# Token setup with single-sided tables: third table and V copied across the partition halves by DMA, turns per group, no drain at the read-back

## What was changed

1. **One-sided tables.** The phase table's column `phase` becomes a quarter turn on the real half and zero on the imaginary half, and is added in all 21 multiples. One sine per group then gives the cosine on partitions 0 to 63 and the sine on 64 to 127, all in one table `ROT`. The absolute values and cosines go. The groups are worked in the order 2, 0, 1.
2. **Turns in integers.** The rounding of the phase of groups 0 and 1 (six VectorE operations) is replaced by two products written as int32 and two shifts. `AL` and `BE` move to PSUM bank 7.
3. **U alone is computed** (three passes instead of six). `V` is `U` with the partition halves exchanged, made by four DMAs from SyncE, each of 64 partitions, in two parts (`SWAPS`: h 0 to 63, then 64 to 255; 128 and 384 KB each). `B2` is made from `B1` in the same way. GpSimd multiplies only `B1`, in the same two parts, with a magnitude table that has the powers outermost. It does so as soon as the sine of group 2 is there.
4. **Magnitudes of groups 0 and 1** are applied in two passes (`mag_first` for chunk 0's columns, `mag` for the rest), together 3584 columns instead of 7168.
5. **`tables(n)`** copies halves of 64 partitions: two copies for the real parts, two each for `wi` and `zi` in even chunks, two for `im` in odd ones. The real parts on partitions 0 to 63 go to both halves of PSUM bank 7 or 4. The imaginary parts on 64 to 127 go to both halves too, negated for 64 to 127: to PSUM bank 6 for VectorE (`wi`), and to SBUF (`IM_ZW`) for GpSimd (`zi`, `im`). GpSimd now waits for them in each chunk.
6. **TensorE** starts `WB` only after `mag`, followed by three idle products instead of nine. Its eviction is awaited before chunk 1.
7. **`pool.drain()`** behind the read-back of the slots is taken out.

The diff, cut to its core:

```diff
+        ROT, U, V = cut(big, 4 * Q, G3), cut(big, 7 * Q, Q), cut(big, 8 * Q, Q)
+        IM_ZW, B1, B2 = cut(big, R2, 2 * Q), ROT[:, 2 * Q:3 * Q], cut(big, R2 + 2 * Q, Q)
+        ZI, WI_ = (IM_ZW[:, k * Q:(k + 1) * Q] for k in range(2))
...
+        MAG_B, CR, CI = cut(big, 0, AW - 1, H), cut(big, 3 * Q, Q), cut(big, R2 + 9 * Q, Q)
+        MAG_ZW = PS.rearrange("p b x -> p (b x)")[:, 0:2 * H * (AW - 1)].rearrange("p (g h a) -> p g h a", g=2, a=AW - 1)
+        RE_BANK, IM_BANK, WARM, WB_BANK = (7, 4), 6, 5, 3
+        AL, BE = PS[:, RE_BANK[0], 0:H], PS[:, RE_BANK[0], H:2 * H]
...
+        SWAPS = ((0, 2 * HC), (2 * HC, H))
...
-        GROUPS = range(3)
+        GROUPS = (2, 0, 1)
...
+        R = S_
+        TURNS = BASE.bitcast(I32)
+        TURN_Z, TURN_W, TURN_B = (TURNS[:, k * H:(k + 1) * H] for k in range(3))
         X3, X4, X5 = SA[10], SA[11], SA[15]
-        AL, BE = SH, CH
...
-            sp.wait_ge(set_v.sem, set_v.at("V"))
+            halves = ((slice(0, HALF), slice(HALF, P)), (slice(HALF, P), slice(0, HALF)))
+            for x, (h0, h1) in enumerate(SWAPS):
+                sp.wait_ge(set_g.sem, set_g.at("mag2" + "ab"[x]))
+                for to, at in halves:
+                    sp.dma_start(by_8(B2)[to, h0:h1], by_8(B1)[at, h0:h1]).then_inc(s_b2[x], 16)
+            sp.wait_ge(set_v.sem, set_v.at("U"))
+            for x, (h0, h1) in enumerate(SWAPS):
+                for to, at in halves:
+                    sp.dma_start(hc(V)[to, h0:h1], hc(U)[at, h0:h1]).then_inc(s_v[x], 16)
...
+                last = act.activation(MAG_ZW[:, :, :, j - 1], RHOB[:, 0:2 * H].rearrange("p (g h) -> p g h", g=2), ACT.Exp, scale=float(j))
...
+                last = act.activation(MAG_B[:, j - 1, :], RHO, ACT.Exp, scale=float(j))
...
-            act.wait_ge(set_v.sem, set_v.at("fw"))
...
-                    out = by_8(group(TURN, g))[:, :, j]
-                    if g == 2:
-                        last = act.activation(out.bitcast(I32), R, ACT.Identity, scale=float(j) * TURN_STEPS, bias=ec("phase"))
-                    else:
-                        last = act.activation(out.bitcast(I32), (RZ, RW)[g], ACT.Copy, scale=float(j) * TURN_STEPS)
+                    last = act.activation(by_8(group(TURN, g).bitcast(I32))[:, :, j], TURNS[:, g * H:(g + 1) * H], ACT.Identity,
+                                          scale=float(j) / 2**WRAP, bias=ec("phase"))
                 last.then_inc(set_a.now(f"t{g}"), 1)
-            firsts_done(act)
             for g in GROUPS:
-                kt, turn, sin, cos = (powers(group(x, g)) for x in (KT, TURN, SIN, COS))
-                act.wait_ge(set_v.sem, set_v.at(f"kt{g}"))
-                act.activation(sin, kt.bitcast(I32), ACT.Sin, scale=(-2 if g == 2 else 2) * SIN_PI / WHOLE_TURN).then_inc(set_a.now(f"sin{g}"), 1)
-                act.activation(turn, kt.bitcast(I32), ACT.Abs).then_inc(set_a.now(f"abs{g}"), 1)
-                act.wait_ge(set_a.sem, set_a.at(f"abs{g}"))
-                act.activation(cos, turn, ACT.Sin, scale=-2 * SIN_PI / WHOLE_TURN, bias=ec("half_pi")).then_inc(set_a.now(f"cos{g}"), 1)
+                act.wait_ge(set_v.sem, set_v.at(f"wrap{g}"))
+                act.activation(powers(group(ROT, g)), powers(group(KT, g)).bitcast(I32), ACT.Sin, scale=2 * SIN_PI / WHOLE_TURN).then_inc(
+                    set_a.now(f"sin{g}"), 1)
 
...
-                act.activation(PS[:, 4 + n % 2, :].rearrange("p (g x) -> p g x", g=2),
-                               COS.rearrange("p (g x) -> p g x", g=3)[:, 0:2, n * HC * 8:(n + 1) * HC * 8], ACT.Copy).then_inc(
-                    tok_t.now(f"zw_{n}"), 1)
+                for half in range(2):
+                    last = act.activation(bank(RE_BANK[n % 2], half, 2), turned(ROT, n, 0, 0, 2), ACT.Copy)
+                last.then_inc(tok_t.now(f"re_{n}"), 1)
+                if n == 0:
+                    act.wait_ge(set_v.sem, set_v.at("mag"))
                 if n % 2 == 0:
+                    for half in range(2):
+                        last = act.activation(bank(IM_BANK, half, 1), turned(ROT, n, 1, 1, 2), ACT.Copy, scale=(1.0, -1.0)[half])
+                    last.then_inc(tok_t.now(f"wi_{n}"), 1)
+                groups = 2 - (n + 1) % 2
+                for half in range(2):
+                    last = act.activation(turned(IM_ZW, n, half, 0, groups), turned(ROT, n, 1, 0, groups), ACT.Copy, scale=(1.0, -1.0)[half])
+                last.then_inc(tok_t.now(("zi" if n % 2 == 0 else "im") + f"_{n}"), 1)
+
...
+            act.wait_ge(set_v.sem, set_v.at("mag_first"))
+            tables(0)
             act.wait_ge(wb_p.sem, wb_p.at("wb"))
-            act.activation(WB, PS[:, 7, :].rearrange("p (a d) -> p a d", a=AW), ACT.Copy).then_inc(wb_a.now("wb"), 1)
-            act.wait_ge(set_v.sem, set_v.at("cos1"))
-            tables(0)
+            act.activation(WB, PS[:, WB_BANK, :].rearrange("p (a d) -> p a d", a=AW), ACT.Copy).then_inc(wb_a.now("wb"), 1)
             tables(1)
...
-            pool.wait_ge(set_v.sem, set_v.at("V"))
-            pool.wait_ge(set_a.sem, set_a.at("cos2"))
-            pool.tensor_tensor(powers(B1), powers(B1), powers(MAG_B), ALU.mult).then_inc(set_g.now("cos2"), 1)
-            pool.tensor_tensor(powers(B2), powers(B2), powers(MAG_B), ALU.mult).then_inc(set_g.now("sin2"), 1)
-            pool.wait_ge(set_v.sem, set_v.at("cos1"))
-            pool.wait_ge(set_g.sem, set_g.at("sin2"))
+            pool.wait_ge(set_a.sem, set_a.at("sin2"))
+            for x, (h0, h1) in enumerate(SWAPS):
+                b1 = powers(B1)[:, h0:h1]
+                pool.tensor_tensor(b1, b1, MAG_B[:, :, h0:h1].rearrange("p a h -> p h a"), ALU.mult).then_inc(set_g.now("mag2" + "ab"[x]), 1)
...
+                if n == 0:
+                    pool.wait_ge(s_v[0], 32)
+                    pool.wait_ge(s_b2[0], 32)
+                if n == 2:
+                    pool.wait_ge(s_v[1], 32)
+                    pool.wait_ge(s_b2[1], 32)
+                pool.wait_ge(tok_t.sem, tok_t.at(("zi" if u == 0 else "im") + f"_{n}"))
...
+            def wrap(g):
+                act_done(f"t{g}")
+                v.tensor_scalar(powers(group(KT, g)).bitcast(I32), powers(group(TURN, g)).bitcast(I32), WRAP, None, ALU.logical_shift_left).then_inc(
+                    set_v.now(f"wrap{g}"), 1)
...
-            for k, out, by in (("z", RZ, 64.0), ("w", RW, 8.0)):
-                own()
-                v.tensor_scalar(KS, R, by, MAGIC, ALU.mult, ALU.add).then_inc(set_v.now("n" + k), 1)
-                own()
-                v.tensor_scalar(KS, KS, MAGIC, None, ALU.subtract).then_inc(set_v.now("m" + k), 1)
-                own()
-                v.scalar_tensor_tensor(out, R, by, KS, ALU.mult, ALU.subtract).then_inc(set_v.now("f" + k), 1)
+            own()
+            v.tensor_scalar(TURN_B, R, WHOLE_TURN, None, ALU.mult).then_inc(set_v.now("turn_b"), 1)
+            v.tensor_scalar(TURN_W, R, -WHOLE_TURN, None, ALU.mult).then_inc(set_v.now("turn_w"), 1)
+            own()
+            v.tensor_scalar(TURN_Z, TURN_B, 6, None, ALU.logical_shift_left).then_inc(set_v.now("frac_z"), 1)
+            v.tensor_scalar(TURN_W, TURN_W, 3, None, ALU.logical_shift_left).then_inc(set_v.now("frac_w"), 1)
...
+            wrap(2)
...
+            wrap(0)
+            wrap(1)
...
-            v.tensor_tensor(hc(U), hc(CR), over(AL), ALU.mult).then_inc(set_v.now("A1"), 1)
-            v.tensor_tensor(hc(V), hc(CR), over(BE), ALU.mult).then_inc(set_v.now("A2"), 1)
-            own()
-            v.tensor_tensor(hc(CR), hc(CI), over(BE), ALU.mult).then_inc(set_v.now("B1"), 1)
-            own()
-            v.tensor_tensor(U, U, CR, ALU.add).then_inc(set_v.now("U"), 1)
-            v.tensor_tensor(hc(CI), hc(CI), over(AL), ALU.mult).then_inc(set_v.now("B2"), 1)
-            own()
-            v.tensor_tensor(V, V, CI, ALU.subtract).then_inc(set_v.now("V"), 1)
-            act_done("mag_zw")
-            for g in range(2):
-                sin, cos, mag = powers(group(SIN, g)), powers(group(COS, g)), MAG_ZW[:, g * H:(g + 1) * H, :]
-                act_done(f"cos{g}")
-                v.tensor_tensor(sin, sin, mag, ALU.mult).then_inc(set_v.now(f"sin{g}"), 1)
-                v.tensor_tensor(cos, cos, mag, ALU.mult).then_inc(set_v.now(f"cos{g}"), 1)
-            own()
-            dve.wait_ge(set_g.sem, set_g.at("sin2"))
+            v.tensor_tensor(hc(U), hc(CR), over(AL), ALU.mult).then_inc(set_v.now("A"), 1)
+            v.tensor_tensor(hc(CI), hc(CI), over(BE), ALU.mult).then_inc(set_v.now("B"), 1)
+            own()
+            v.tensor_tensor(U, U, CI, ALU.add).then_inc(set_v.now("U"), 1)
+            act_done("sin1")
+            for name, h0, h1 in (("mag_first", 0, HC), ("mag", HC, H)):
+                rot = ROT[:, 0:2 * Q].rearrange("p (g h a) -> p g h a", g=2, a=AW)[:, :, h0:h1, 1:AW]
+                v.tensor_tensor(rot, rot, MAG_ZW[:, :, h0:h1, :], ALU.mult).then_inc(set_v.now(name), 1)
```

(17 more changed lines are left out.)

62 lines of the change are left out of this document (23 added, 39 removed).

## The computation

```python
h = _L0_tok_ref(x, log_dt, log_w_real, w_imag, 512)       # tokens: a long convolution kernel
h = jnp.concatenate([h, txt], axis=1)
h = h + _L0_attn_ref(_layernorm(h), ...)                  # latent attention
h = h + _L0_ffn_ref(_layernorm(h), ...)                   # shared MLP and 8 routed experts, top 2
...
dt = jnp.exp(log_dt);  w = -jnp.exp(log_w_real) + 1j * w_imag
dtA = w * dt[:, None]                                     # H = 256 by N = 64
Cm = Cc * (jnp.exp(dtA) - 1.0) / w                        # 8 batches of Cc
K = jnp.einsum('chn,hnl->chl', Cm, jnp.exp(dtA[:, :, None] * jnp.arange(L)))   # L = 512
return 2 * K.real
```

## The kernel as it stood

| what | us |
|---|---|
| median of 3 runs | 843.73 |
| lowest and highest | 843.35, 846.97 |
| the profiled execution | 849.2 |
| its span, first to last instruction | 847.5 |

### Profiler output for the unedited kernel

The page is one execution under the profiler, slowest core; times in us unless marked ns, Lnnn a source line. Parts: engine busy times, 40 slices in busy tenths (PEclk is TensorE's granted clock), DMA queues, the critical chain, the costliest instruction groups (busy, mean ns, idle before and its releaser), DMA issues.

```text
span 847.5 us, 19001 instructions
## 1 busy us (share of the span) xinstructions
PE 752.2 (89%) x6735; PEld 469.3 (55%) x6736; DVE 500.9 (59%) x929; ACT 305.0 (36%) x578; POOL 349.8 (41%) x366
## 2 busy tenths in 40 slices
PE   0059998888999999999997978999999999999995
PEld 0059996654455555564553534655656566566652
DVE  7998747587883766767842523554444444444443
ACT  6934325244224261543322312333232232322321
POOL 2087644151480130300166742545554454554433
PEclk9999999899999999999999999999999999999998
DMA  5022145045344051977432539798867767667654
GB/s 216 0 76 72 49 146 170 26 100 125 94 109 102 27 165 38 193 204 192 92 104 52 145 79 174 164 156 136 149 124 136 138 126 145 133 127 147 116 97 62
DMA packets 126894, 99.74 MB, mean 118 GB/s; under 512 B 95888, under 2 KB 96016, under 8 KB 126320
## 3 DMA queue, kind: packets, MB, share of 16 engines
q1 hardware_dynamic: 99344, 43.64, 23.3%
q0 software_dynamic: 14240, 30.06, 18.4%
q10 hardware_dynamic: 13248, 25.17, 10.8%
HBM read 48.46 MB, written 28.15 MB: 90 GB/s over the span
## 4 chain that ended last, share of the span: by engine, by line
PE 67%; DVE 10%; POOL 7%; DMA 6%; issue 6%; ACT 2%; another core or an unknown queue 1%; SPq 1%; POOLq 0%; DVEq 0%; ACTq 0%
PE PS L2200 10%; PE PS L2202 10%; PE PS L2201 10%; PE PS L648 7%; PE PS L1145 6%; PE PS L1147 6%; PE PS L1146 6%; POOL slots_dram L1755 5%; PE PS L805 2%; DMA out_dram<-work 2%; PE PS L2223 2%; DMA big<-big 2%; DVE big L1505 1%; DMA big<-x_dram,work 1%; DVE work L1510 1%
## 5 line engine op out<-in xcount | busy, mean ns | idle before, releaser
L2200 PE MATMUL PS<-big,work 128*128 x493 | 165.2, 335 | 4.3 <-DMA work<-big 2.0
L2202 PE MATMUL PS<-big,work 128*128 x493 | 165.0, 335 | 0.0
L2201 PE MATMUL PS<-big,work 128*128 x493 | 165.0, 335 | 0.0
L2372 POOL DMA_INDIRECT out_dram<-work x55 | 88.1, 1602 | 111.2 <-DMA out_dram<-work 74.3
L2265 ACT ACTIVATE work<-PS 128x768 f16<-128x768 f16 x55 | 44.6, 810 | 164.2 <-PE PS L2223 102.8
L2314 DVE SCALAR_TENSOR_TENSOR work<-work 128x352 f16<-128x352 f32 x55 | 32.2, 585 | 92.6 <-ACT work L2272 92.6
L1755 POOL DMA_INDIRECT slots_dram<-work x48 | 48.3, 1006 | 85.6 <-DVE work L2116 61.4
L2356 POOL DMA_INDIRECT big<-x_dram,work x55 | 55.6, 1010 | 46.1 <-POOL work L2353 46.1
L2200 PEld LDWEIGHTS PS<-big,work 128*128 128x128 f16 x493 | 48.2, 98 | 39.0 <-issue 5.8
L2202 PEld LDWEIGHTS PS<-big,work 128*128 128x128 f16 x493 | 48.2, 98 | 35.9 <-issue 0.3
L2201 PEld LDWEIGHTS PS<-big,work 128*128 128x128 f16 x493 | 48.2, 98 | 33.3
(11 more groups left out here) (288 smaller groups left out, 1653.1 us busy)
## 6 DMA issues: line engine op xcount, KB each, us to landing
big<-in_weights ACTq DMA_DIRECT2D x33, 272.0 KB, 3.4
work<-in_weights ACTq DMA_DIRECT2D x31, 272.0 KB
work<-in_shared ACTq DMA_DIRECT2D x28, 256.0 KB, 2.9
x_dram<-big SPq DMA_DIRECT2D x24, 256.0 KB, 2.4
out_dram<-big SPq DMA_DIRECT2D x24, 256.0 KB, 4.5
big<-in_par SPq DMA_DIRECT2D x1, 1185.0 KB, 10.9
big<-in_c_real SPq DMA_DIRECT2D x1, 1024.0 KB, 6.1
big<-in_c_imag SPq DMA_DIRECT2D x1, 1024.0 KB, 8.1
```

What stands on the lines that cost most here:

```text
L2200: pe.matmul(out, x_high, w_high, start=start, stop=False)
L2201: pe.matmul(out, x_high, w_low, start=False, stop=False)
L2202: return pe.matmul(out, x_low, w_high, start=False, stop=stop)
L2372: pool.indirect_dma_start(out_d, bass.IndirectOffsetOnAxis(ap=S_NUM[u][:, 0:1], axis=0), YO[u], None, compute_op=ALU.add).then_inc(s_add[u ...
```

## On the chip

The edit saved 1.5% of the run time.

| kernel | runs | median us | lowest and highest |
|---|---|---|---|
| before | 4 | 845.35 | 843.35, 848.21 |
| after | 4 | 830.38 | 825.12, 835.92 |
| after, profiled execution | 1 | 835.92 (span 834.1) | |

The ratio is 0.9851, with a 95% interval of 0.9805 to 0.9896: faster by 1.5%. The forecast was 829.6, with a range of 826.5 to 836.5. The medians differ by 15.0 and 14.2 us, where 14.1 was forecast. The four runs of after lie 11 us apart, and the profiled one is the slowest. Much of what follows is about that spread.

A forecast was written before the change was run, and what follows sets the result against it. TensorE sets the pace wherever it has operands, so time is won only at its waits in the setup and the read-back. Setup 9.9 and read-back 4.2 off the 843.73 median gave 829.6 us, range 826.5 to 836.5.

The forecast's parts named there:

- Setup, VectorE up to the wraps: Setup before the first U pass: VectorE's savings gain zero, since ScalarE's 21 turns still start at 19.71.
- Setup, VectorE behind the wraps: Setup from U passes to P1: fewer passes and magnitude columns put P1 at 42.3, 11.5 us earlier.
- The copies: Setup DMAs exchanging halves for V and B2: V's first part lands at 41.8, in time for GpSimd at 43.8.
- the cover: Slack between the landing of V's first part and GpSimd's need at 43.8: 2 us, 0.4 at the worst.
- GpSimd next: Setup, ahead of chunk 1: GpSimd needs 11.3 us from 43.8, so chunk 1 is ready at 55.1.
- The wait of 1.6 us: TensorE's wait ahead of chunk 1: chunk 0 finishes at 53.5, GpSimd's products are ready at 55.1.
- Setup in sum: Whole setup: chunk 1 begins at 55.1 instead of 65.0, a gain of 9.9 us, bounds 7.9 and 11.5.
- Read-back: 2.5 for the drain: Behind the slots' read-back: removing the drain moves gathers and tile 2 forward 2.5 us, bounds 0 to 3.2.
- The seven semaphore waits: Waits between the read-back's landing and the next copy, taken as already met, so costing nothing.
- Read-back: 1.7 for the clock: Routed tile 2: shorter idle ahead of it avoids a half-level clock stretch of 3.4 us, gaining 1.7 us.
- The rivals: Drain not the wait 0.25; copies late 0.12; more of the start kept 0.08; no effect 0.05; clock 0.02.
- The clock turns it over: Chunks: TensorE kept at 1.2 GHz, 7.6 us more per chunk, 850.9 at three chunks; chance 0.02.

The follow-up runs named there:

- the strided magnitudes: The changed kernel with group 2's magnitudes written with the powers innermost again (every eighth element); 833.41 us, one run.
- the nine idle products: The changed kernel with nine idle products ahead of chunk 0 instead of three; 828.39 us, one run.
- the run without the drain: The kernel before with only the drain behind the read-back taken out; 837.81 us (ten runs), ratio 0.9955.
- both groups: First runs and a repeat of the unaltered changed kernel, each against the kernel before: 830.38 against 845.35 us, and 827.33 against 841.49.
- both parts awaited: The changed kernel with GpSimd's first product waiting for both parts of the V and B2 copies, not the first alone; 827.84 us, one run.
- GpSimd's magnitude behind U: The changed kernel with GpSimd applying group 2's magnitude only after VectorE's last U pass; 836.79 us, one run.

## Afterwards

### Why the prediction was right, point by point

- **Setup, VectorE up to the wraps: "zero".** Wrong by 1.2 us. The step that failed is "they start at 19.71 whatever VectorE saves, because the load of the sine table stands at 17.70". It took the seven exponentials ahead of that load over at their old 0.49 us each. Their output had become contiguous, and they took 0.32: 1.2 us for the seven. The rest of the 1.8 us is an earlier start of the exponentials, 13.61 against 14.24. The kernel with the old writes shows how much of it counted: the U pass began 0.85 later, and chunk 1 0.38 later. VectorE's own sum, last wrap at 30.1, came out at 29.2.
- **Setup, VectorE behind the wraps.** Forecast 10.7 us from the U pass to P1, measured 41.45 - 30.39 = 11.06. The 0.4 us is the add beside GpSimd.
- **The copies.** In time, as forecast, and the cover was needed: one part later would have cost 2.5 us. It would have cost them at chunk 0 already, which the forecast had left out. V's first part was issued at 37.7 and 38.2, and each of its two DMAs landed 3.9 us after its issue, the second at 42.1: near my 41.8, and 1.2 us ahead of GpSimd's start at 43.27. The later landing, near 43, that was estimated from the Trainium skill ("SBUF — State Buffer", "Can I just issue two DMAs to hit both halves?") did not come. Over 39 to 40 us, when such copies alone were moving, the trace has 250 GB/s, more than the 196 GB/s for 64 partitions that the prediction reckoned with there; the measurement decides.
- **GpSimd next.** Right in kind and nearly in size: 11.3 us from the first G2 to the end of chunk 1's, forecast 11.3, and the nine idle products show that TensorE had slack. The wait of 1.6 us was 0.44 and 1.05 in the two profiles of after, as chunk 0 ran slowly for 2.6 and 1.3 us. I had costed that slowness at nothing because this wait would take it in. That is what happened.
- **Setup in sum:** 9.9 forecast, 10.5 measured.
- **Read-back: 2.5 for the drain.** Too small: 3.2, the upper bound that I had. The seven semaphore waits that I took as met were met. That is the price at the copy and at tile 0. For the time of the whole kernel there is only the 3.8 us of the run without the drain, whose interval is 0.7 to 6.9.
- **Read-back: 1.7 for the clock.** This step failed. It rested on one profile, in which a gap of 2.01 us had left the clock alone and one of 3.85 had not. In after the clock fell behind a gap of 2.74 us at tile 0, and stood at 0.68 for 496 to 500. The low stretch moved to another tile and did not go. Nor does the length of the gap decide: at gaps of 2.6 to 3.3 us ahead of the same tile the clock stayed at 1.00 in four profiles, one of them with the same 2.74 us, and fell in six. And the gap of 3.85 at tile 2 was, as far as the profiles tell, the mark of an execution in which TensorE came late. The sum of both terms, 4.2, is near the 3.8 measured for the drain alone, by two errors of opposite sign.
- **The rivals.** None came true. "The clock turns it over" was right that the clock could eat much of the gain and wrong about the place: not in the chunks but in the attention, some 8 us between the two profiles of after, and a low mean clock in 4 of 22 runs. The kernel before has such runs too: 5 of its 50 beside the experiments have a mean clock of 0.972 to 0.975, at 847.3 to 849.2 us. So it hardly moves the ratio, and it makes a single profile a poor measure.
- **The profile against the median.** 849.2 - 14.1 = 835.1 was forecast for the profiled execution, and 835.9 came. That is luck in part: between the ends of the chunks and the read-backs each profile had a loss of its own, some 6 us in before and some 8 in after. The median's 829.6 against 830.38 is closer than four runs that lie 11 us apart can tell; what both groups bear out is a gain of 14 to 15 us.

### What to carry to other kernels

A gap on TensorE has two prices: its length, and the granted clock behind it, which may stay down for far longer (some 3 to 24 us behind the same 2.6 us gap here) or not fall at all. Filling that gap with idle products kept the clock up there in three profiles of three, and no run of 18 had a low mean clock, against 4 of 22; but in one of the three the clock fell at the next gap instead, and a shorter median is not clear of the noise. So compare two or more profiles of one kernel before a gap or a clock in a single one is made a term of a sum: here the same kernel differed by 8 us at the same place. And when the output layout of an operation changes, price the operation anew, on the engine that writes it and on the one that reads it.

### What the runs showed of the hardware that was not expected

- ScalarE's exponentials of 256 columns took 0.49 us each into every eighth element and 0.32 us into contiguous ones.
- GpSimd's multiply of 1792 columns took 4.24 us with its second operand's powers innermost, and 5.13 to 5.15 with a step of 1024 bytes between neighbours. The Trainium skill ("GPSIMD Engine Reference", "7. Performance pitfalls for Q7 kernels") gives half as much again for reads with a step over 8 bytes. The trace agrees in sign; the size was 21%, with one of two operands read so.
- VectorE's add of two SBUF operands lost 0.47 us of the 0.61 us in which a GpSimd pass was still running. The Trainium skill calls the pair of ports that the two share an exclusive lock ("SBUF — State Buffer", "SBUF: two separate sides"), held for a whole instruction. The trace agrees in kind: a full block until GpSimd's end would have cost 0.61. Passes with an operand in PSUM, such as `L610`, kept their 3.94 us beside GpSimd in the run where GpSimd was moved over them (3.95).
- A drain of GpSimd cost 3.2 us behind the small read-back. At the one near the end it sat idle for 7.9 us. Where that was taken out, 5.3 us came back behind the last scatter; where the first was taken out, the idle at the later one did not grow (7.59 us in the earlier trace rows, 7.53 in before without the first drain).
- In chunk 0 the matmuls ran at about half their later rate for 1.3 and 2.6 us in the two profiles of after, with a group every 0.43 us and not every 0.23. A view of that stretch prints a granted clock of 1.00, but this is no reading: the first clock entry of these traces stands at 46.69 and 48.00 us, where the slow stretch ends, and what lies ahead of the first entry is printed as 1.00. Where the same slow groups are covered by entries, the clock is 0.50: over 48.4 to 51.6 us with both parts awaited and over 54.5 to 58.5 with GpSimd's magnitude behind U. So this is the lower of the two levels, as the prediction had it for the idle products ahead. With the strided magnitudes chunk 0 had no slow stretch at all, with the same three idle products.
